# Moving the zero fill of an expert table from ScalarE's DMA queue to SyncE's, with the next layer's small weights loaded ahead of it

### Which function is being tuned?

```python
x = x + L0_xattn(layernorm(x), ctx)         # 16 heads, softmax
x = x + L0_ffn(layernorm(x))                # 16 experts of 64, top 4 in 2 of 4 groups, plus a shared part
x = x + L1_xattn(layernorm(x), ctx)         # x1 @ W1.T + mean(ctx) @ W2.T + b: no softmax
x = x + L1_ffn(layernorm(x))                # 8 logits, top 1 of 7 experts, plus a shared gated part
x = x + L2_xattn(layernorm(x), ctx)
x = x + L2_ffn(layernorm(x))                # 8 experts, top 2
x = x + L3_xattn(layernorm(x), ctx)
x = x + L3_ffn(layernorm(x))                # 64 experts, top 4
```

### Which lines change?

The 17 pieces are issued by SP instead of ACT: 12 in layer 0's FFN, 3 in layer 1's attention, 2 in layer 1's routing. The one semaphore becomes three, taken in turn, and SP issues piece n only when piece n-3 has landed, so that at most three are in flight. The three loads of layer 1's attention and the router weight of layer 1 get buffers for the whole program and are issued by SP at the start of layer 0's FFN, ahead of the pieces. Everything that waited for the one semaphore waits for the three. No arithmetic changes.

```diff
 class Core:
-        self.rows3, self.rows3_zero = nc.dram_tensor("rows3", [TABLE3, P], F32), self.sem("rows3_zero")
+        self.rows3, self.rows3_zero = nc.dram_tensor("rows3", [TABLE3, P], F32), [self.sem(f"rows3_zero{k}") for k in range(3)]
+        self.a1_w, self.a1_bias = self.sb("a1_w", [P, 2, P], F32), self.sb("a1_bias", [1, P], F32)
+        self.a1_one_hot, self.e1_router = self.sb("a1_one_hot", [B, B, P], F32), self.sb("e1_router", [P, E_GATED], F32)
...
-def zero_pieces(c, act, first, last):
+def zero_pieces(c, sp, first, last):
...
     for n in range(first, last):
-        act.dma_start(c.rows3[part * n:part * n + part, :].rearrange("(p n r) d -> p n (r d)", p=P, r=ZEROS // P), zeros).then_inc(c.rows3_zero, 16)
+        need(sp, c.rows3_zero[n % 3], 16 * (n // 3))
+        sp.dma_start(c.rows3[part * n:part * n + part, :].rearrange("(p n r) d -> p n (r d)", p=P, r=ZEROS // P), zeros).then_inc(c.rows3_zero[n % 3], 16)
+
+
+def wait_for_zeros(c, eng):
+
+    for k in range(3):
+        eng.wait_ge(c.rows3_zero[k], 16 * len(range(k, ZERO_PIECES, 3)))
...
 class Router0:
     def loads(self, sp):
         sp.dma_start(self.bias[:, :], self.arg["f0_bias"]).then_inc(self.loaded, 16)
         sp.dma_start(self.spread_f[:, :], self.arg["spread0"]).then_inc(self.loaded, 16)
+        c = self.c
+        sp.dma_start(c.a1_w[:, :, :], self.arg["a1_w"].rearrange("n p d -> p n d")).then_inc(c.a1_in, 16)
+        sp.dma_start(c.a1_bias[:, :], self.arg["a1_bias"]).then_inc(c.a1_in, 16)
+        sp.dma_start(c.a1_one_hot[:, :, :], self.arg["one_hot8"]).then_inc(c.a1_in, 16)
+        sp.dma_start(c.e1_router[:, :], self.arg["e1_router"]).then_inc(c.e1_in, 16)
+        sp.wait_ge(c.zeros_set, 1)
+        zero_pieces(c, sp, 0, 12)
...
-    def act_beside(self, act, n):
-        if n == 0:
-            act.wait_ge(self.c.zeros_set, 1)
-        if n % 3 == 0:
-            zero_pieces(self.c, act, n // 3, n // 3 + 1)
...
 def layer1_attention(c, arg):
             def _(sp):
-                sp.dma_start(w[:, :, :], arg["a1_w"].rearrange("n p d -> p n d")).then_inc(loaded, 16)
-                sp.dma_start(bias[:, :], arg["a1_bias"]).then_inc(loaded, 16)
-                sp.dma_start(one_hot[:, :, :], arg["one_hot8"]).then_inc(loaded, 16)
+                zero_pieces(c, sp, 12, 15)
                 cols = E_GATED * GATED_COLS // 8
...
-                zero_pieces(c, act, 14, 16)
...
 def experts_phase(c, layer, arg, routes=None):
-                    sp.dma_start(w_router[:, :], arg[f"e{layer}_router"]).then_inc(loaded, 16)
+                    if layer == 1:
+                        zero_pieces(c, sp, 15, ZERO_PIECES)
+                    else:
+                        sp.dma_start(w_router[:, :], arg[f"e{layer}_router"]).then_inc(loaded, 16)
                     sp.wait_ge(owner_done, 1)
                     sp.dma_start(owner_row[:, :], owner_f[:, 1:2]).then_inc(owner_in, 16)
```

More of the change, by code:

```diff
@@ L113, in __init__ @@
         self.rows_in = nc.dram_tensor("rows_in", [TABLE, P], F32)
-        self.rows3, self.rows3_zero = nc.dram_tensor("rows3", [TABLE3, P], F32), self.sem("rows3_zero")
+        self.rows3, self.rows3_zero = nc.dram_tensor("rows3", [TABLE3, P], F32), [self.sem(f"rows3_zero{k}") for k in range(3)]
         self.zeros_set = self.sem("zeros_set")
+        self.a1_w, self.a1_bias = self.sb("a1_w", [P, 2, P], F32), self.sb("a1_bias", [1, P], F32)
+        self.a1_one_hot, self.e1_router = self.sb("a1_one_hot", [B, B, P], F32), self.sb("e1_router", [P, E_GATED], F32)
+        self.a1_in, self.e1_in = self.sem("a1_in"), self.sem("e1_in")
         self.wiping = False
@@ L239, in background @@
             cols = E_GATED * GATED_COLS // 8
-            sp.wait_ge(c.rows3_zero, 16 * ZERO_PIECES)
+            wait_for_zeros(c, sp)
             sp.dma_start(c.wb[:, cols * (6 + i):cols * (7 + i)], arg["f2_w"][:, cols * (6 + i):cols * (7 + i)]).then_inc(c.w2_in, 16)
@@ L1167, in _ @@
                         nc.scalar.activation(r[:, n % RB, :], up_bank[n % 2][:, :], ACT.Relu).then_inc(act_done, 1)
-                    router.act_beside(act, n)
                 if q == 0 and not gate:
@@ L1371, in layer1_attention @@
     with Phase(c, "a1_") as ph:
-        w = ph.sb("w", [P, 2, P], F32)
-        bias = ph.sb("bias", [1, P], F32)
-        one_hot = ph.sb("one_hot", [B, B, P], F32)
+        w, bias, one_hot = c.a1_w, c.a1_bias, c.a1_one_hot
         mean = ph.sb("mean", [P, B], F32)
         rows = ph.sb("rows", [B, P], F32)
-        loaded, mean_ready, rows_out, rows_ready = (ph.sem(n) for n in ("loaded", "mean", "rows_out", "rows_ready"))
+        mean_ready, rows_out, rows_ready = (ph.sem(n) for n in ("mean", "rows_out", "rows_ready"))
         out_done, added = ph.sem("out_done"), ph.sem("added")
@@ L1390, in _ @@
             def _(pe):
-                pe.wait_ge(loaded, 48)
+                pe.wait_ge(c.a1_in, 48)
                 pe.wait_ge(mean_ready, 1)
@@ L1616, in pool_scatter @@
         if b == 0:
-            pool.wait_ge(c.rows3_zero, 16 * ZERO_PIECES)
+            wait_for_zeros(c, pool)
         pool.wait_ge(self.pos_done, b + 1)
@@ L1948, in experts_phase @@
         if routes is None:
-            w_router = sb("w_router", [P, E], F32)
+            w_router = sb("w_router", [P, E], F32) if layer != 1 else c.e1_router
             key = sb("key", [P, NT, E], F32)
@@ L2067, in _ @@
                 def _(pe):
-                    pe.wait_ge(loaded, 16)
+                    pe.wait_ge(c.e1_in if layer == 1 else loaded, 16)
                     for t in range(NT):
@@ L2085, in _ @@
                 def _(act):
-                    if layer == 1:
-                        zero_pieces(c, act, 16, ZERO_PIECES)
                     act.wait_ge(logits_done, 1)
```

1 line of the change is left out of this document (removed).

### Where does the old version spend its time?

The page is one execution under the profiler, slowest core; times in us unless marked ns, Lnnn a source line. Parts: engine busy times, 40 slices in busy tenths (PEclk is TensorE's granted clock), DMA queues, the critical chain, the costliest instruction groups (busy, mean ns, idle before and its releaser), DMA issues. The chain is left out here.

```text
span 1460.6 us, 22374 instructions
## 1 busy us (share of the span) xinstructions
PE 972.2 (67%) x6407; PEld 566.6 (39%) x6408; DVE 687.0 (47%) x2298; ACT 506.5 (35%) x1002; POOL 480.9 (33%) x756
## 2 busy tenths in 40 slices
PE   4699998768855699747777721999318551999300
PEld 2233333444634366522333320666205430777300
DVE  6688886443123333355565430333335764533222
ACT  2488787512111133124454400333114440233100
POOL 2424320145300400425464235000441565322375
PEclk8699999879765799955787655999759985899755
DMA  5345544299998011123443101111121111454222
GB/s 195 102 144 188 172 137 144 84 419 419 419 413 355 30 40 40 37 89 121 136 146 116 59 20 49 37 41 41 42 57 35 52 43 45 118 144 137 74 52 67
DMA packets 113713, 184.75 MB, mean 126 GB/s; under 512 B 13691, under 2 KB 86157, under 8 KB 103765
## 3 DMA queue, kind: packets, MB, share of 16 engines
q1 hardware_dynamic: 93364, 91.85, 20.1%
q10 hardware_dynamic: 11040, 72.88, 12.1%
q0 software_dynamic: 9216, 18.89, 4.4%
HBM read 66.78 MB, written 116.39 MB: 125 GB/s over the span
## 5 line engine op out<-in xcount | busy, mean ns | idle before, releaser
L662 DVE TENSOR_REDUCE a_neg_max<-bank 128x1 f32<-128x512 f32 x256 | 163.2, 684 | 42.3 <-PE bank L857 40.0
L722 ACT ACTIVATE wb<-bank 128x512 f32<-128x512 f32 x256 | 145.3, 600 | 47.3 <-PE bank L879 46.7
L2033 POOL DMA_INDIRECT e_back<-rows_out,e_pos x48 | 45.5, 948 | 240.8 <-DMA rows_out<-e_y 137.4
L657 DVE CUSTOM_DVE_ANT_0 bank<-bank,a_tri 128x128 f32<-128x128 f32 (+1 forms) x256 | 84.4, 387 | 57.5 <-PE bank L852 57.0
L2285 PE MATMUL bank<-ident,e_xs 128*128 128x128 f32 x192 | 56.0, 295 | 82.8 <-DMA e_xs<-rows_in 52.1
L879 PE MATMUL bank<-a_QS,a_KS 51*128 51x256 bf16 x512 | 92.4, 276 | 17.1 <-DMA a_QS<-a_m_rows 9.8
L857 PE MATMUL bank<-a_KS,a_QS 48*128 48x512 bf16 x256 | 97.4, 412 | 6.8 <-DMA a_QS<-a_q_dram 6.0
L2024 POOL DMA_INDIRECT rows_in<-xn,e_pos x48 | 46.6, 970 | 141.0 <-SPq L1106 92.9
L2391 DVE COPY e_xT<-bank 128x128 f32<-128x128 f32 (+1 forms) x96 | 40.3, 419 | 105.1 <-PE bank L2285 103.5
L2397 DVE TENSOR_TENSOR e_h<-e_silu,bank 128x512 f32<-128x512 f32 x64 | 44.0, 687 | 90.0 <-PE bank L2302 45.4
L1621 POOL DMA_INDIRECT rows<-xn,r_pos x64 | 62.7, 980 | 68.3 <-DVE r_pos L1611 50.9
(11 more groups left out here) (343 smaller groups left out, 2209.1 us busy)
## 6 DMA issues: line engine op xcount, KB each, us to landing
rows<-wb ACTq DMA_DIRECT2D x17, 4096.0 KB, 31.4
rows_in<-wa SPq DMA_DIRECT2D x8, 1024.0 KB, 9.6
wa<-in_f_w SPq DMA_DIRECT2D x8, 1024.0 KB, 7.1
rows_out<-e_y SPq DMA_DIRECT2D x32, 256.0 KB, 2.5
a_KS<-a_k_dram SPq DMA_DIRECT2D x32, 192.0 KB
wa<-in_f_w SPq DMA_DIRECT2D x8, 768.0 KB, 7.3
wb<-in_f_w SPq DMA_DIRECT2D x8, 768.0 KB, 19.6
a_QS<-a_q_dram SPq DMA_DIRECT2D x56, 96.0 KB
```

The source lines that it names most:

```text
L657: nc.vector.tensor_tensor_reduce(out=a_bank[n % 3][:, near], in0=a_bank[n % 3][:, near], in1=tri[:, :, :].rearrange("q n k -> q (n k)")[:, ...
L662: nc.vector.tensor_reduce(least, a_bank[(2 * n + t) % 3][:, :], AX.X, ALU.max, negate=True).then_inc(max_done, 1)
L722: nc.scalar.activation(E[:, h % EBUFS, 512 * u:512 * u + 512], b_bank[u][:, :], ACT.Exp).then_inc(exp_done, 1)
L2033: pool.indirect_dma_start(out=back[:, n % BACK, :], out_offset=None, in_=rows_out[:, :], in_offset=bass.IndirectOffsetOnAxis(ap=pos[:, n:n ...
```

### How long did it take before?

| | us |
|---|---|
| median of 3 runs (1466.31 to 1471.22) | 1469.67 |
| the profiled execution | 1463.06 |
| its span, first to last instruction | 1460.6 |
| PE busy in the span | 972.2 (67%) |
| DVE busy | 687.0 (47%) |
| ACT busy | 506.5 (35%) |
| POOL busy | 480.9 (33%) |
| bytes moved by DMA | 184.75 MB, mean 126 GB/s |

### Faster or slower?

The edit saved 1.1% of the run time.

The changed kernel takes 1452.2 us (median of three runs, 1449.9 to 1453.28) against 1469.67 before: a ratio of 0.9887, with a 95% interval of 0.9857 to 0.9917. That is 17.5 us or 1.1% less, faster by more than the 0.3% named above. The forecast was 1453. The profiled execution took 1449.9 us, its span is 1448.2.

A forecast was written before the change was run, and what follows sets the result against it. Zeros on ACT's queue stall ACT and PE, and PE waits for small loads; engines gain 24.3 to 27.0 us, but the zeros' drain holds the owner row, leaving 16.6: 1469.67 - 16.6 = 1453.1, say 1453; range 1443 to 1459.

The forecast's parts named there:

- The drain and the owner row: Layer 1's routing: owner row, queued behind two zero pieces, lands only when the zeros run out; DVE waits 8 to 10 us.
- Its size: DVE's last step of layer 1's routing comes at 466.4 instead of 483.02: 16.6 us gained, bounds 15.3 to 18.2.
- The start of the drain: Layer 0's FFN: after SP's loads, four new at 0.34 to 0.42 us each, first piece issued at 281.0, moving at 282.2.
- The gap near 403: Between the FFN's twelve pieces and layer 1's attention's first piece, DMA idles 0.7 us at most; holes over 2 us refute.
- What stood between the drain's end and DVE's step: End of layer 1's routing: owner row lands 1.5 us after the zeros run out, with bounds of 0.3 and 2.5.
- ACT's issues: Layer 0's FFN: without ACT's long issue of zeros, second products come about 21.7 us apart; FFN ends 9.8 to 12.5 us earlier.
- Layer 1's small loads: Layer 1: attention's first product 0.3 us after block start, 11.9 us gained; router products 2.6 us earlier from the early weight.
- sustained activity releases the throttle: Layer 1's attention: by this rule, 24 us of products would soon run at 2.4 GHz; the prediction kept their length instead.
- Nobody waits: Layer 1's attention: SP stands until 414 for queue room for layer 2's six loads; block ends at some 428, so no cost.
- That the owner row is not held: Rival, layer 1's routing: owner row does not wait for zeros, engines decide; 1444 us, or 1442.7 to 1445.4; chance 0.12.
- That the FFN doesn't get shorter: Rival, layer 0's FFN: something other than ACT's issue paces it; gain of 6 us, 1463.7; chance 0.10.
- That the queue trickles: Rival, zero pieces: each of 14 waits costs time; 2.4 us each gives 1487; chance 0.04 slower, 0.02 near no change.

The follow-up runs named there:

- owner_first: The changed kernel with SP issuing layer 1's owner row ahead of the last two zero pieces instead of behind them; 1441.98 us, ratio 0.9811.
- owner_act: The changed kernel with layer 1's owner row issued by ACT, in the other queue, instead of SP; 1450.36 us, ratio 0.9892.
- after_again: The changed kernel once more, unchanged, with more runs in a second set; 1453.63 us, ratio 0.991 to the kernel before.
- zeros_first: The changed kernel with the first three zero pieces issued ahead of the four small loads; 1456.39 us, ratio 0.992.
- flight2: The changed kernel with at most two zero pieces in flight instead of three; 1453.72 us, ratio 0.9899.
- zeros_only: The changed kernel with layer 1's four small loads put back in their blocks, ahead of the pieces there; 1458.31 us, ratio 0.9935.
- loads_only: The kernel before with layer 1's four small loads moved to layer 0's FFN, ACT still issuing the zeros; 1456.67 us, ratio 0.9937.

### Why was the prediction right, and where its terms were off?

**The drain and the owner row: right.** It said that the engines would gain more than the DMAs, and that DVE would wait 8 to 10 us for the owner row: 8.93, landing 12.1. owner_first shows that the two pieces ahead of the row are the cause, and owner_act that the queue is a part of it and not the whole: in the other queue, beside the same zeros, the row still took 7.6 us. The rate was 419 GB/s where 417 was taken, and data moved for 468.4 - 285.6 = 182.8 us where 182.3 was worked out.

**Its size: 2 us too large.** By the mark the gain is 14.5 us, and 12.3 in after_again, both below the bounds of 15.3 to 18.2. The terms that failed:
- The start of the drain. Four new loads were to take 0.34 to 0.42 us each to issue. `a_w` took 2.13, so the first piece was issued 4.13 us after SP's first load (284.62 - 280.49) where the prediction had 2.4 (281.0 - 278.58). In after_again `a_w` took 0.43 but `e_router` 1.10, and the piece came at 3.17.
- The gap near 403, "0.7 us at most". There is one of some 0.2 us in the first profile and of about 3 us in after_again, where the FFN was longer: a hole of the size that the prediction named as its refutation, and it took 2 us of that run's gain.
- What stood between the drain's end and DVE's step: 1.5 us taken, 470.37 - 468.4 = 2.0 measured.

In the first profile these make up the difference: data moved 5.1 us after SP's first load instead of 3.6, which is 1.5; the drain was 0.5 longer and its end 0.5 later, and 0.4 had been allowed for the gap: 2.1 = 16.6 - 14.5.

An earlier start of the zeros would not have brought it back. In the changed kernel, after_again, zeros_first and flight2 the first piece is issued 4.13, 3.17, 1.81 and 2.42 us after SP's first load, and the marks (189.9, 192.1, 191.9, 190.4) don't follow that; they lie 65.4 to 65.6 us behind a1 (124.5, 126.6, 126.5, 124.8). The three pieces of layer 1's attention can't be issued before that block starts, so its start sets the mark too, and in the first profile both limits met. The prediction had it at 121.1 to 123.8 (399.7 to 402.4, less 278.58). It was later because the stretch up to the FFN's first second product, which the prediction kept at its length, was longer. Here it is in the kernel before, the changed kernel and after_again (columns as in the earlier trace rows, PEclk third from the end):

```profile
278.58:319.52 40.94, 29.94 (x89) 13.49 (x90) 23.36 (x87) 12.14 (x19) 18.27 (x16) 0.71 0.84 344
280.49:323.05 42.56, 31.01 (x89) 13.96 (x90) 23.37 (x87) 12.13 (x19) 18.29 (x16) 0.68 0.92 376
281.77:326.34 44.57, 33.23 (x89) 15.86 (x89) 23.37 (x87) 12.14 (x19) 18.30 (x16) 0.65 0.96 387
```

Length times mean granted clock is 29.1, 28.9 and 29.0: the same work, with more of it at 1.2 GHz. Why the clock differed is open, but it isn't the moved zeros: owner_act and zeros_only, with the zeros on SP, took 40.94 and 40.95.

The medians, 17.5 and 13.8 apart in the two comparisons, scatter around this by the variation of the rest of the program, so that 1453.0 against 1452.2 is closer than the terms deserve.

**ACT's issues: right in kind, smaller in size.** PE in layer 0's FFN, the second products:

```profile
323.05 9.20 PE L1146 MATMUL bank<-wa,wb 128*128 128x128 f32 x80
344.79 9.20 PE L1146 MATMUL bank<-wa,wb 128*128 128x128 f32 x80
366.53 9.20 PE L1146 MATMUL bank<-wa,wb 128*128 128x128 f32 x80
385.33 10.61 PE L1146 MATMUL bank<-wa,wb 128*128 128x128 f32 x80 [2.92 <-POOL wb L1227]
```

The intervals of 21.74 us are exact, and no relu waits for an issue. The last product still waits for POOL, 2.92, and took 10.61 us for 11.91, at a mean granted clock of 0.86 for 0.76. The first product came 42.6 us after SP's first load, where it was 40.9 before. Behind it 10.8 us were gained, inside the 9.8 to 12.5, but with those 1.7 us lost 9.1 were left at the start of layer 1's attention (a1 at 124.5 for 133.6).

**Layer 1's small loads: right.** PE's first product of the attention, its last, and the router's products:

```profile
405.32 0.59 PE L1399 MATMUL bank<-a_w,a_mean 128*8 128x128 f32 x2 [1.26 <-ACT a_mean L1409]
...
429.20 0.79 PE L1405 MATMUL bank<-a_rows,a_one_hot 8*128 8x128 f32 x2
...
439.05 6.96 PE L2078 MATMUL bank<-e_router,xnT 128*128 128x8 f32 x32 [0.93 <-PEq L189]
```

The first product starts 0.37 us after its block where it took 12.1 before, 11.8 gained for 11.9; the router's wait fell from 3.55 to 0.93, the 2.6 foreseen. The products took the 24 us of before, at a granted clock of 0.50 (1.2 GHz) throughout, as the stretch 408 to 429 above shows. The Trainium skill's rule that sustained activity releases the throttle (page "TensorE: Matmul & The Clock Gate", section "What's actually happening") did not show in these 24 us either. Together the engines gained 9.1 + 11.8 + 2.6 = 23.5 us, just under the 24.3 to 27.0: DVE was done at 461.44, 181.0 after SP's first load, and without the wait the mark of owner_first is close to that, 179.9.

**"Nobody waits" for SP in layer 1's attention: right by little.** SP was to stand until 414, by bytes; it stood until 429.67 (408.17 + 21.50 in its timeline), and PE's last product ended at 430.0. For the same six loads it stood 8.43 us before, without zeros in their queue. Something other than bytes counts for room in the queue; what, is not settled.

**The rivals.** That the owner row is not held: no, though in another queue it was held for 7.6 us only. That the FFN doesn't get shorter: no, by 9.1 us, and in zeros_only by 9.9. That the queue trickles: not with three or two in flight, fully with one.

### What carries over to other kernels?

When a bulk transfer moves to another queue, list every small transfer that this queue carries later and who waits for it: each has to go ahead of the bulk (earlier, or just before it), and only then do the engines' gains reach the end. A wait for the bulk's end need not mean that its bytes are too many: here the same bytes, held back for the one small row while the DMAs stood idle for 11 us, cost nothing beside the next stage. Bulk that is split over blocks can run dry where one block ends, and then an earlier start buys nothing. And an engine that issues bulk into a full queue stands in the issue itself, so give that to the engine whose time nobody needs, and compare its end with the block's.

### What did the runs show of the hardware that was not expected?

- Two pieces of 4 MB in flight give the full 419 GB/s; one gives 339, since 2.3 us pass from landing to the next piece's first bytes.
- A 0.5 KB transfer took 1.9 to 2.0 us when nothing moved, 5.3 (loads_only, where the zeros ran out some 3 us into it) and 7.6 us in another queue beside the zeros, and 12.1 behind two pieces in its own.
- Issuing a small load took up to 6.41 us behind three pieces; and up to 2.13 us behind no more than the FFN's own two loads, where the next execution took 0.43 for the same load.
- The same program from SP's first load of layer 0's FFN to the start of layer 1's attention took 123.5, 124.5 and 126.6 us in three executions (owner_first, the changed kernel, after_again), so a single profile can't judge a step of 2 us. The granted clock accounts for it: without the stretch up to the first second product (43.03, 42.56, 44.57) and the last second product (9.20, 10.61, 10.73) 71.3 us are left in each.
